# Cross-attention with a routed feed-forward layer: the order of the first matmuls, fills and constant terms in the head of the kernel

## The diff under test

TensorE runs 13 warm-up matmuls instead of 11. On TensorE the matmul `bias` moves behind `k:1` and `q:1`. On ScalarE its copy `bp` moves behind the four evacuations of `k` and `q` of batch 1. On VectorE the low part `qlo:0` moves ahead of `bw:0`. On GpSimd the fill of batch 0's query stack moves ahead of `ones`, and the fill of batch 2's moves behind the first root, `rs1:0`. Nothing else differs.

```diff
-NWARM = 11
+NWARM = 13
...
     "tensor": """
-        k:0@0 xT:0@1 v:0@2 q:0@1 mean@0 xT:1@3 bias@4 k:1@5 q:1@1 max:0.0@2 max:0.1@6 max:0.2@4 v:1@0 v:2@1
+        k:0@0 xT:0@1 v:0@2 q:0@1 mean@0 xT:1@3 k:1@5 q:1@1 bias@4 max:0.0@2 max:0.1@6 max:0.2@4 v:1@0 v:2@1
...
     "scalar": """
-        c:0 wq bo kfill:1 qfill:1 wkh wvh xTE:0 khi:0 chi:1 chi:2 n1:1 qhi:0 vE:0 xTE:1 khi:1 bp kw:1 qhi:1 qw:1
+        c:0 wq bo kfill:1 qfill:1 wkh wvh xTE:0 khi:0 chi:1 chi:2 n1:1 qhi:0 vE:0 xTE:1 khi:1 kw:1 qhi:1 qw:1 bp
...
     "vector": """
-        warm edge kfill:2 st1:0 n1:0 st1:1 kfill:0 klo:0 ws:0 bw:0 qlo:0 st1:3 st1:2 wsl:0 wfc mx:0.0 mx:0.2
+        warm edge kfill:2 st1:0 n1:0 st1:1 kfill:0 klo:0 ws:0 qlo:0 bw:0 st1:3 st1:2 wsl:0 wfc mx:0.0 mx:0.2
...
     "gpsimd": """
-        ident ones qfill:2 qfill:0 rs1:0 wkl rs1:1 clo:1 clo:2 earlier wvl rs1:3 rs1:2 klo:1 qlo:1 xo:0 xo:3
+        ident qfill:0 ones rs1:0 qfill:2 wkl rs1:1 clo:1 clo:2 earlier wvl rs1:3 rs1:2 klo:1 qlo:1 xo:0 xo:3
```

## What the kernel has to compute

```python
def _L0_xattn_ref(query, key_value, Wq, bq, Wk, bk, Wv, bv, Wo, bo):
    Q = query @ Wq.T + bq
    K = key_value @ Wk.T + bk
    V = key_value @ Wv.T + bv
    ...
    scores = jnp.einsum('bhsd,bhtd->bhst', Q, K) * scale
    attn = jax.nn.softmax(scores, axis=-1)
    ctx = jnp.einsum('bhst,bhtd->bhsd', attn, V)
    ctx = ctx.transpose(0, 2, 1, 3).reshape(B, S, D_MODEL)
    return ctx @ Wo.T + bo

x = x + _L0_xattn_ref(_layernorm(x, axis=-1), ctx_2048, L0_xattn_Wq, ...)
x = x + _L0_ffn_ref(_layernorm(x, axis=-1), L0_ffn_G, ...)
```

## The kernel as it stood

| | us |
|---|---|
| median of 3 runs | 116.45 |
| lowest and highest | 116.4, 117.71 |
| the profiled execution's own time | 117.16 |
| its span in the profile | 115.3 |
| TensorE (PE) busy | 105.6 (92% of the span) |
| VectorE (DVE) busy | 89.2 (77%) |
| ScalarE (ACT) busy | 73.0 (63%) |
| GpSimd (POOL) busy | 52.9 (46%) |

### Its profile

The page is one execution under the profiler, slowest core; times in us unless marked ns, Lnnn a source line. Parts: engine busy times, 40 slices in busy tenths (PEclk is TensorE's granted clock), DMA queues, the critical chain, the costliest instruction groups (busy, mean ns, idle before and its releaser), DMA issues.

```text
span 115.3 us, 2303 instructions
## 1 busy us (share of the span) xinstructions
PE 105.6 (92%) x880; PEld 80.8 (70%) x880; DVE 89.2 (77%) x181; ACT 73.0 (63%) x131; POOL 52.9 (46%) x84
## 2 busy tenths in 40 slices
PE   6986849999998799999999999999999999999960
PEld 6966619898786546567777768666868886688840
DVE  5428999889989997979999898974685999861150
ACT  1994942989676977892769566999935446312100
POOL 6985893897989800220060231265529277000000
PEclk9999999999999999999999999999999999999999
DMA  2999393767454000670000000000000000002222
GB/s 64 371 355 381 123 384 106 265 247 261 180 189 187 9 0 6 259 271 22 0 11 0 0 0 2 9 0 0 6 0 0 0 0 0 0 0 91 96 81 104
DMA packets 8469, 11.76 MB, mean 102 GB/s; under 512 B 713, under 2 KB 5002, under 8 KB 8458
## 3 DMA queue, kind: packets, MB, share of 16 engines
q1 hardware_dynamic: 7912, 11.09, 27.0%
q10 hardware_dynamic: 546, 0.53, 1.3%
HBM read 4.21 MB, written 1.05 MB: 46 GB/s over the span
## 4 chain that ended last, share of the span: by engine, by line
PE 77%; DVE 12%; POOL 6%; issue 1%; POOLq 0%
PE unit L743 26%; PE unit L843 13%; PE unit L833 8%; PE unit L817 8%; PE unit L852 6%; DVE rowmax L665 4%; POOL qstack L383 3%; PE unit L900 3%; PE unit L899 3%; PE unit L898 3%; PE unit L859 2%; PE unit L885 2%; DVE kstack L607 2%; DVE xn L621 1%; POOL vaug L387 1%; DVE hid L638 1%
## 5 line engine op out<-in xcount | busy, mean ns | idle before, releaser
L665 DVE TENSOR_REDUCE rowmax<-unit 128x4 f32<-128x1024 f32 x32 | 37.6, 1218 | 3.3 <-PE unit L817 3.2
L526 ACT ACTIVATE probs<-unit 128x1024 f32<-128x1024 f32 x32 | 31.1, 1029 | 6.4 <-PE unit L833 6.3
L843 PE MATMUL unit<-probs,vaug 128*32 128x256 f32 x256 | 16.3, 384 | 0.0
L833 PE MATMUL unit<-qstack,kstack 64*128 64x256 f32 x128 | 13.3, 308 | 1.0 <-DVE rowmax L665 0.8
L833 PEld LDWEIGHTS unit<-qstack,kstack 64*128 64x128 f32 x128 | 9.1, 185 | 6.4 <-issue 2.8
L431 POOL TENSOR_TENSOR un<-uT,rden 128x256 f32<-128x256 f32 x8 | 5.0, 623 | 18.0 <-DVE rden L675 18.0
L817 PE MATMUL unit<-kstack,qstack 63*128 63x256 f32 x128 | 12.6, 299 | 0.3 <-DVE rowmax L665 0.2
L817 PEld LDWEIGHTS unit<-kstack,qstack 63*128 63x128 f32 x128 | 9.1, 185 | 3.5 <-issue 1.1
L843 PEld LDWEIGHTS unit<-probs,vaug 128*32 128x32 f32 x256 | 7.1, 109 | 5.4 <-issue 0.7
L743 PE MATMUL unit<-wf,x2T 128*128 128x136 f32 (+1 forms) x40 | 8.2, 344 | 0.0
L732 DVE TENSOR_TENSOR xs<-unit,xs 128x512 f32<-128x512 f32 (+1 forms) x5 | 2.8, 582 | 6.6 <-PE unit L900 6.6
(11 more groups left out here) (145 smaller groups left out, 227.2 us busy)
## 6 DMA issues: line engine op xcount, KB each, us to landing
kstack<-k_hi SPq DMA_DIRECT2D x8, 256.0 KB, 2.9
qstack<-q_hi SPq DMA_DIRECT2D x8, 256.0 KB, 2.7
xs<-x SPq DMA_DIRECT2D x4, 256.0 KB, 6.0
kstack<-k_lo SPq DMA_DIRECT2D x4, 256.0 KB, 2.6
qstack<-q_lo SPq DMA_DIRECT2D x4, 256.0 KB, 2.8
cT<-ctxT SPq DMA_DIRECT2D x3, 256.0 KB, 5.5
out<-xs SPq DMA_DIRECT2D x3, 256.0 KB, 2.1
wf<-wffn SPq DMA_DIRECT2D x1, 648.0 KB, 6.8
```

The lines of the kernel that those rows point to most:

```text
L526: act.activation(probs[:, n % NPAIR], unit[BANK["attn", b, i] // 2][:], ACT.Exp, scale=SCALE)\
L665: dve.tensor_reduce(rowmax[:, b % 2, :, :, i].rearrange("p t j -> p j t"), unit[BANK["max", b, i] // 2][:], AX.X, ALU.max).then_inc(done[" ...
L833: ins = pe.matmul(pair[:, j, t], kstack[b][rows, i, t * P:(t + 1) * P], qstack[b][rows, i], start=True, stop=True)
L843: ins = pe.matmul(dst[QUAD * j:QUAD * (j + 1), i % 2], vaug[:, b % NVALUE, t, 4 * i + j], probs[:, n % NPAIR, j % 2, t], start=(t == 0), s ...
```

## Expected

The prediction took VectorE to cap the gain: 0.9 us of earlier start plus 0.86 us of two waits, less about 0.5 us of new waiting, makes 1.3 us; 116.45 - 1.3 = 115.15, say 115.2 us, range 114.0 to 116.5.

## On the chip

Run time went down by 0.71%.

The changed kernel takes 115.53 us at the median, the kernel before 116.4 us (19 runs each). The ratio is 0.9929, with a 95% interval of 0.9903 to 0.9955: a gain of about 0.9 us, clear of the noise and well under 2%. In some executions the mean granted clock is near 0.985 and the time about 1 us longer, and the ratios, unlike the medians, leave out those that lie over 1.5% above the fastest of their kernel.

What follows compares the result with a forecast made beforehand.

Steps and rivals of the forecast that it cites:

- The earlier root brings batch 0's queries forward by 0.9 us: Head of the kernel: normalised rows start up to 1.78 us earlier; after the warm-ups' delay batch 0's queries gain about 0.9 us.
- The extra warm-ups put off the first product by up to 0.92 us: TensorE's start: two extra warm-ups are four matmul passes at 0.23 us each, delaying its first product by up to 0.92 us.
- the root's 1.78 us: GpSimd's head: one fill of 1.78 us, half of 3.55, goes behind the root, so normalised rows can start that much earlier.
- TensorE does batch 1's keys and queries some 3 us earlier: TensorE, with the constant row out of the way: batch 1's keys and queries can come some 3 us earlier.
- VectorE caps the gain, at the price of a new wait of about 0.5 us: Before the first row maximum at 21.77 us: VectorE's work is unchanged; it newly waits about 0.5 us for the queries' high part.
- Both of VectorE's waits, 0.37 and 0.49 us, vanish: VectorE from the first row maximum to 33.8 us: its only two idle times there, together 0.86 us, are gained.
- the way to a slower end: Third score product: constant terms, queued behind the queries, hold its bank; warm-ups' 0.92 us reach the queries fully; about 117.2 us.

## Review

### Why the prediction was right on the time and wrong in terms of its sum

The main cause of the measured 0.9 us is that two orders were changed together: TensorE no longer waits for the constant row before batch 1's keys and queries, and VectorE makes the low part of batch 0's queries, which frees the PSUM bank of batch 1's queries, before the constant terms. Batch 1's keys started 2.3 us earlier, the value products behind the first scores 0.93 us earlier (21.27 for 22.20), and that lasted to the end. With the moves around the constant row alone, on TensorE, ScalarE and VectorE, the kernel took 115.37 us, as with the whole change (115.53). With the warm-ups and the fills alone it took 116.32 us. With the constant row's matmul and copy moved alone it took 116.88 us, because batch 1's queries waited 1.08 us for the low part. With VectorE's swap alone it took 118.32 us: TensorE stood idle 1.96 us for the constant terms and then ran at half clock; the one execution at full clock took 116.63.

Point by point, against a forecast of 115.2 us (a gain of 1.3) from a sum of 0.9 and 0.86, less 0.5:

- *The earlier root brings batch 0's queries forward by 0.9 us.* This is the first step that failed. The normalised rows started 1.63 us earlier and ended 0.06 us earlier; the queries ended at 13.70 us for 13.76. The forecast priced the fill behind the root at nothing once it was off the waiting chain. But there it runs beside the VectorE instructions that the root releases, and holds them back: 1.86 us for the first in place of 0.41. With the fill moved away to a later place, and nothing else, these took 0.41 us each and the kernel 114.07 us.
- *The extra warm-ups put off the first product by up to 0.92 us.* It started 0.85 us later (6.81 for 5.96). That cost nothing, since its end at 8.89 us lay ahead of the normalised rows' at 9.47. The number of warm-ups was not tried by itself. Taking the 0.92 off the root's 1.78 us was no sound sum either: the transpose of the rows starts at the later of the two, and TensorE had stood idle only 1.35 us before it. With 0.92 of that taken by warm-ups, 0.43 us would have been left at those lengths.
- *TensorE does batch 1's keys and queries some 3 us earlier.* The keys started at 15.45 us for 17.77 and the queries at 16.96 for 19.40, so 2.3 and 2.4 us; the size was a little off, the mechanism right.
- *VectorE caps the gain, at the price of a new wait of about 0.5 us.* The new wait was 0.59 us, and VectorE's first row maximum came 0.98 us earlier: 0.06 from the head, 0.37 from a wait that vanished and 1.14 from the constant terms, less 0.59. The 1.14 were not in the forecast, which had VectorE's work unchanged: the terms shrank from 3.30 to 2.16 us, as one GpSimd subtraction instead of two now stands beside them. With the swap alone they also took only 2.13 us. And the cap was not VectorE: its fourth row maximum waited 0.55 us for TensorE, whose third score product waited 0.81 us for the copy of the constant row on ScalarE.
- *Both of VectorE's waits, 0.37 and 0.49 us, vanish.* The first did, the second became 0.55. TensorE's third score product needs the bank of the constant row, whose copy was now queued behind four evacuations. The forecast had this wait as the way to a slower end; it came, as a cap and not as a loss. With the copy moved one place up VectorE's wait was 0.28 us, the value products waited 0.41 us for VectorE, and the kernel took 115.08 us. So VectorE is the next limit, about 0.3 us behind.

So it is partly luck that the time fell inside the range, because errors offset each other: 0.84 us too much for the head and about 0.5 us too much for a wait that stayed, against about 1.1 us left out for the shorter constant terms.

### What to carry to other kernels

Before a long GpSimd instruction is moved off a waiting chain, look at what VectorE will run beside it in the new place: an instruction that is released at that moment may be blocked for the whole length of the one you moved (here 1.86 us in place of 0.41). The other way round, a reorder can shorten work by taking it out from beside such an instruction (here the constant terms, by 1.14 us). When work is taken out of an engine's way, follow the buffers too: here the move paid only together with the one that freed the bank of the next product, and either alone was worth nothing or less. And where the gain may depend on which of two engines starts first, read single executions, not only the median.

### What the runs showed of the hardware

How VectorE and GpSimd block each other was not expected to be this sharp. The normalisation took 0.41 us alone, 1.86 beside the fill (1.80 us), and 1.34 to 1.47 beside the subtraction `wk_lo` (1.26 to 1.35 us): it ends about 0.15 us after the other ends. In the one profiled execution in which the second instruction got through ahead of `wk_lo`, by 0.11 us, it was not slowed (0.40 us); in the changed kernel it shows a start 0.05 us ahead and was held up all the same. The Trainium skill says in "SBUF — State Buffer", section "Who interferes with whom", that VectorE's second pair of ports is GpSimd's only one, and that when VectorE works in a mode that uses both pairs, whichever instruction issues first has the shared pair to its end and the other is fully blocked. The trace agrees, with 1.86 us beside 1.80.

Not every pair blocks. The last constant term (two inputs, 1x256) took 1.37 us beside the subtraction `wv_lo`, but 0.41 us in the run where the fill (15.44 to 17.24 us) stood beside it. The same section of the Trainium skill says that an instruction with two inputs is held back by a GpSimd instruction that reads, not by one that only writes; the 0.41 us beside the fill agree.

TensorE's granted clock was at half (0.50, 1.2 GHz) for some 3 us after an idle time of 1.96 us in the run with the swap alone, while in the profile of the kernel before an idle time of 1.67 us at the same place left it full. Nor does the same list always go the same way: in the run with the swap, one of ten executions had a mean granted clock of 1.000 and nine had 0.985 or 0.971. What decides was not tried.
